# Products with zeros added in the head of a one-layer LSTM block, and three bias products moved

## What was changed

The products with zeros ahead of the bias products become eight instead of five. Three more are put after the first x tile is turned, and six more in the middle of `first_x_part`, ahead of `turn_x(1)`. Only gate c's bias is spread before the first x tile is turned; those of I, O and F are spread in `first_x_part`, each after one of the first three pieces of w_c. All products with zeros go to a bank (`Y_BANK`) that nothing reads at that time.

```diff
-        WARM_PRODUCTS = 5
+        WARM_PRODUCTS = 8
...
             def first_x_part():
...
                     if 0 < k:
                         wait_split(load, k - 1)
                         add_to(bank, hi[:, k - 1, :], w_lo[C][:, k - 1, :])
+                    if k < KC - 1:
+                        spread_bias(SPREAD_ORDER[k + 1])
                 pe.wait_ge(x_lo_ready, 1)
                 for k in range(KC):
                     if k == KC // 2:
+                        fill(6)
                         turn_x(1)
                     add_to(bank, lo[:, k, :], w_hi[C][:, k, :])
...
+            def fill(products):
+                for _ in range(products):
+                    blank_products(Y_BANK)
+
             def spread_bias(g):
...
             blank_products(C).then_inc(banks_opened, 1)
-            for _ in range(WARM_PRODUCTS):
-                blank_products(Y_BANK)
+            fill(WARM_PRODUCTS)
             pe.wait_ge(pick_ready, 1)
             pe.wait_ge(bias_hi_ready, 1)
             pe.wait_ge(bias_lo_ready, 1)
-            for g in SPREAD_ORDER:
-                spread_bias(g)
+            spread_bias(C)
             pe.wait_ge(ident_ready, 1)
             turn_first_x()
+            fill(3)
             first_x_part()
```

## What the kernel has to compute

```python
def reference(x, w, u, bias, w_freq_real, w_freq_imag, ffn_bias):
    def lstm(s, w, u, bias):                    # gates i, f, o (sigmoid), c (tanh)
        x_proj = einsum('sbi,ih->sbh', s, w) + bias
        # step: g = x_proj[t] + h_prev @ u; c = f*c_prev + i*cand; h = o*tanh(c)
        ...
    def ffn(s, real, imag, b):
        y_freq = einsum('bnd,do->bno', fft(s), real + 1j * imag)
        return real_part(ifft(y_freq)) + b
    x = x + layernorm(lstm(layernorm(x), w, u, bias))
    x = x + layernorm(ffn(layernorm(x), w_freq_real, w_freq_imag, ffn_bias))
    return x
```

## Baseline

| | us |
|---|---|
| median of 3 runs | 226.58 |
| lowest, highest run | 226.53, 251.66 |
| profiled execution, its own time | 227.26 |
| its span (slowest core, core 4) | 225.5 |
| PE busy | 211.0 (94%) |
| DVE busy | 142.5 (63%) |
| ACT busy | 93.4 (41%) |

### Profiler output for the unedited kernel

One profiled execution on the slowest core, in us unless ns is written; L12 is line 12 of the kernel. 1 busy time (PEld: TensorE's weight loads), 2 busy tenths in 40 slices (PEclk: granted clock), 3 DMA queues, 4 the chain that ended last, 5 costly groups with the idle time before them and its releaser, 6 DMA issues.

```text
span 225.5 us, 2760 instructions; the slowest of 8 cores (223.0 to 225.5 us)
## 1 busy us (share of the span) xinstructions
PE 211.0 (94%) x946; PEld 172.5 (76%) x946; DVE 142.5 (63%) x296; ACT 93.4 (41%) x152; POOL 34.8 (15%) x58
## 2 busy tenths in 40 slices
PE   5859999779999999999999999999999999999990
PEld 3537888768888888888888888888888888888880
DVE  3538785998898865790449625943593367126983
ACT  3639493846852228214632155016501651035051
POOL 4010000000022311313004200400040002001273
PEclk9755999999999999999999999999999999999998
DMA  5999999643201142146302360241025102300023
GB/s 110 215 313 335 326 316 336 179 176 81 89 0 47 46 132 57 47 141 158 124 0 85 114 169 9 90 154 35 0 79 168 36 3 93 96 0 0 0 93 140
DMA packets 20424, 25.89 MB, mean 115 GB/s; under 512 B 1973, under 2 KB 11445, under 8 KB 20154
## 3 DMA queue, kind: packets, MB, share of 16 engines
q1 hardware_dynamic: 20258, 25.58, 37.1%
q10 hardware_dynamic: 152, 0.14, 0.2%
HBM read 18.89 MB, written 6.82 MB: 114 GB/s over the span
## 4 chain that ended last, share of the span: by engine, by line
PE 83%; DMA 4%; DVE 4%; POOL 3%; ACT 1%; SPq 1%; issue 1%; POOLq 1%; DVEq 0%
PE psum L487 79%; DMA x_tile<-x 4%; POOL y_late L1320 1%; PE psum L559 1%; PE psum L454 1%; PE psum L561 1%; DVE u_lo_c L993 1%; SPq L397 1%; PE psum L560 1%; POOL y_rstd L1291 1%; DVE x_bn L934 1%; POOLq L101 1%; ACT u_hi_c L709 0%; POOL x_rstd L1291 0%; DVE rows L1127 0%
## 5 line engine op out<-in xcount | busy, mean ns | idle before, releaser
L1291 POOL TENSOR_TENSOR x_rstd<-x_ve,minus_half 128x1 f32<-128x1 f32 x16 | 13.7, 858 | 54.8 <-DVE x_ve L938 54.8
L1291 POOL TENSOR_TENSOR h_rstd<-h_ve,minus_half 128x1 f32<-128x1 f32 x8 | 4.8, 598 | 105.7 <-DVE h_ve L938 105.7
L984 DVE TENSOR_TENSOR left_lo<-xn,left_hi 128x512 fp32r<-128x512 f32 x6 | 4.1, 690 | 24.0 <-ACT left_hi L727 24.0
L735 ACT CAST left_hi<-gate_c 128x512 fp32r<-128x512 f32 x6 | 3.7, 622 | 32.4 <-DMA gate_c<-blocks_h 32.4
L768 ACT COPY psum<-bias_all 128x512 f32<-128x512 f32 x28 | 16.5, 591 | 0.9
L487 PE MATMUL psum<-w_hi,left_hi 128*128 128x512 f32 x60 | 16.6, 393 | 0.0
L487 PE MATMUL psum<-w_hi,left_lo 128*128 128x512 f32 x60 | 16.4, 391 | 0.0
L487 PE MATMUL psum<-w_lo,left_hi 128*128 128x512 f32 x60 | 16.2, 392 | 0.0
L487 PE MATMUL psum<-u_hi,left_hi 128*128 128x512 f32 x56 | 15.1, 392 | 0.0
L487 PE MATMUL psum<-u_lo,left_hi 128*128 128x512 f32 x56 | 15.1, 392 | 0.0
L487 PE MATMUL psum<-u_hi,left_lo 128*128 128x512 f32 x56 | 15.0, 390 | 0.0
(11 more groups left out here) (173 smaller groups left out, 494.4 us busy)
## 6 DMA issues: line engine op xcount, KB each, us to landing
w_lo_raw<-w SPq DMA_DIRECT2D x2, 1024.0 KB, 15.9
stage<-spectrum SPq DMA_DIRECT2D x2, 1024.0 KB, 18.7
u_lo_raw<-u SPq DMA_DIRECT2D x2, 1024.0 KB, 20.6
x_tile<-x SPq DMA_DIRECT2D x7, 256.0 KB, 4.7
xn<-blocks_x SPq DMA_DIRECT2D x24, 64.0 KB, 2.2
blocks_h<-gate_io SPq DMA_DIRECT2D x6, 256.0 KB, 2.0
gate_c<-blocks_h SPq DMA_DIRECT2D x24, 64.0 KB, 2.0
blocks_x<-xn SPq DMA_DIRECT2D x6, 256.0 KB, 2.0
```

The lines of the kernel that those rows point to most:

```text
L735: act.copy(*operand_views(left_hi[0], "h", t)).then_inc(h_hi_ready, 1)
L984: dve.tensor_sub(*lo_views(left_lo[side], left_hi[side], "x", t)).then_inc(x_lo_ready, 1)
L1291: pool.tensor_tensor(r[:, t, :], ve[:, t, :], minus_half[:], ALU.pow).then_inc(ready, 1)
```

## Measured

New time over old: 1.0111, so slower.

| | before | after |
|---|---|---|
| median, same chip, 6 runs each | 227.23 us | 229.62 us |
| ratio after / before, 95% interval | | 1.0111 [1.0086, 1.0136] |
| profiled execution, its own time | 227.26 us | 228.96 us |
| its span, slowest core | 225.5 us (core 4) | 227.2 us (core 7) |
| best core of that execution | 223.0 us | 224.7 us |

The kernel became 1.1% slower, 2.4 us by the medians. The prediction of 224.5 us, about 2 us less than before, with a range up to 226.2, was wrong in sign.

What follows compares the result with a forecast made beforehand. The prediction took the slowest core's clock, lost in PE's idle times in the head, as what the change could alter: 226.58 us less 2.4 for a held clock plus 0.3 for late fills, about 224.5 us, range 223.7 to 226.2.

Steps and rivals of the forecast that it cites:

- The prediction's sum: Whole kernel: 226.58 us, less 2.4 us for a held clock, plus 0.3 us for the late second turn, about 224.5 us.
- half a microsecond at the start: Start of the head: three more products, about 0.49 us each, end that late after the bias; w_c's last piece absorbs it.
- The gain of 2.4 us: Head: if all eight cores hold the clock, the slowest ends at 223.1 us as core 5 does, instead of 225.5.
- the price of the six products: Ahead of the second turn: six fills at 0.22 us take 1.3 us in a 0.97 us gap, about 0.3 us late.
- the prediction's sentence on a slower kernel: Ahead of the second turn: if the clock falls, six fills take 2.6 us, 1.6 us late, for 228.2 us.

## Review

### Why the prediction was wrong

**The main cause.** The change puts three pairs of bias products among the first products with w_c, on a TensorE that then has no idle time until the second x tile is turned (transposed), so the turn and all behind it come later. Moving the pairs alone, with no product with zeros added, took the kernel from 227.13 to 229.45 us (ratio 1.0097), as much as the whole change (1.0111). With the pairs put back and all twelve added products kept it was 226.96 us (ratio 0.9990). The start of the second turn went from 14.5 to 15.8 us on the eight cores to 17.3 to 17.8 us with the move alone. The mean span of the eight cores, over the executions that the ratios compare, says the same as the slowest core: 223.9 us before, 226.5 us with the move alone, 226.3 us after the change, 223.7 us with the pairs put back.

**What a moved pair costs.** At half pace, which is 0.43 us from one product of 512 columns to the next, two w_c products and one pair take 2.30 us (11.04 to 13.34 us on core 7 of the changed kernel), and two w_c products alone 0.86 us; so a pair costs 1.44 us there, three cost 4.3 us. (At full pace, in the run with ten products with zeros behind the first turn, the same cycle takes 1.32 us, 10.37 to 11.69 us on core 4; a pair then costs 0.86 us.) Ahead of the first turn, in a row, three pairs took 6 x 0.43 = 2.6 us. The difference is the changes between products of 4 rows and of 128, about 0.29 us each: (2.30 - 4 x 0.43) / 2. With all three pairs in one place the turn came at 16.2 to 16.9 us and the ratio was 1.0034; with one pair moved the turn stayed at 15.0 to 15.7 us and the ratio was 0.9986, since the wait of up to 1.96 us for the second x took it in. The Trainium skill, page "TensorEngine Tiling (Array Packing)", section "Key Properties", says that a change of tiling mode drains TensorE. Whether 4 rows count as another mode no run here shows; that a change of rows costs time the trace does.

**What the move frees is not used.** Ahead of the first turn the pairs filled a time in which TensorE had nothing else: the first rounded x is late because ScalarE makes it behind a bias copy, a seed and two roundings of w_c. With the pairs gone TensorE idled 1.63 to 2.48 us for it, and the w_c products began only about 1 us sooner on a core at half pace (9.28 instead of 10.31 us on core 1). In the whole change the wait was 1.05 to 1.63 us, although three products with zeros had been put there. The three more at the start held the bias pair of gate c back on core 7 alone, the slowest: it started 0.43 us behind its data, on the others 0.14 to 0.20 us, as before. On the mean of the cores ScalarE's copy of that pair began no later than before (6.28 against 6.48 us).

**The step that failed first: the sum had no term for the pairs.** The prediction's sum, 226.58 - 2.4 + 0.3 us, priced the products with zeros alone, and said that the wait for the last piece of w_c absorbs half a microsecond at the start. The three pairs, which the diff puts in the middle of the path, were not priced at all. They are 4.3 us of work at half pace against a wait of 0.3 to 2 us.

**The second: a clock of 1.00 was read as a core at full speed.** The gain of 2.4 us rested on core 5 of the kernel before, "whose clock held at 1.00". Its products started 0.43 us apart up to 13.2 us, the half-clock pace, under a granted clock of 1.00; only then did they come 0.23 us apart. It had lost no clock up to there because it had not come up yet. The Trainium skill, page "TensorE: Matmul & The Clock Gate", section "Wait — 56ns, not 53.3ns?", gives 426.7 ns from start to start for 512 columns on a cold array and 215.7 ns on a warm one; the traces agree with 0.43 us, and are near the other with 0.23 us. So the added products did not extend a state that held. In the traced execution of before three cores (0, 3 and 4) were at full pace in the first bias products and five were not; the three cores that ended first, 2, 5 and 6, were among the five. After the change all eight were at full pace by about 6 us, ahead of a stretch that has waits. All eight cores then lost it between 8.6 and 11.9 us: four within about 0.3 us of the end of the wait for the first rounded x, and four (0, 1, 2 and 4) only 2.8 to 3 us behind it, with TensorE busy in between. They worked at half clock to 18 or 20 us.

**The third: the price of the six products.** It was set at 1.3 us, 0.3 us of it late. They took 2.1 to 2.6 us, mostly at half clock (17.51 to 19.97 us on core 7), as the prediction's sentence on a slower kernel, 228.2 us, had it. That sentence named the direction, but not the cause: without the six the changed kernel took 229.86 us, no less. What they cost ahead of the turn, the stretches behind it gave back in that run's comparison.

**What was right.** A full clock behind the second turn is worth about what was said, 2.4 us: from there to the turn of h, the state of the first time step, it took 20.5 us on core 4 of before, at half clock, 18.7 us on core 5 of before, at full clock, and 17.9 us on core 7 after the change. That is 1.9 to 2.6 us, and the 0.7 us between the last two are not the clock's. And the clock does decide what the moved pairs cost. With ten products instead of three behind the first turn the kernel took 226.96 us, with the pairs where the change puts them; cores 2, 3 and 4, at full speed through the head, turned at 15.1 to 15.8 us and ended at 222.4 to 222.8 us. In the traced execution of before the best core took 223.0 us, but in the 19 compared with this run the best core took 222.2 us on average, so these are no faster than the good cores of before. But cores 5 and 7 ran the ten at half pace (4.1 us instead of 2.5), cores 0 and 6 lost their clock at about 13 us, and these four turned at 17.0 to 17.5 us; core 1 fell later. So the slowest core, 225.4 us, was where it had been before.

**Why a better head wins little.** The time is that of the slowest of eight cores, and a core can lose its clock a second time, in the feed-forward products, where the wait for the first low half of g is 1.8 us. There it costs 1.5 us (18.5 instead of 17.0 us from the turn of h to the first product with u_c, gate c's weights for h). Of the 2.3 us by which core 1 of before stood behind core 5, 1.5 came from there and not from the head, which the prediction had taken for the only source. Core 2 of before fell there too and still ended among the first, at 223.0 us, as its second turn came first of all, at 14.5 us: the spans do not measure the clock alone. With the pairs back and all twelve products, the three slowest cores were the three that fell there. Why all eight fell there in the traced execution without the six products, and none in that with them, stays open; with the pairs moved alone it was three.

### What to carry to other kernels

Work that fills an engine's idle time is known to be harmless only where it stands: before moving it between the pieces of a load, add up the whole chain up to the next wait at the slower clock, with the changes between shapes, and see how much that wait can take in. Products with zeros sized for full clock take almost twice as long where the engine is at half pace (ten took 2.5 and 4.1 us), so price them there. Read the clock from the distance between products of one shape, not from the clock column alone, and look for all stretches in which the slowest core differs from the best before a difference of spans is put down to one.

### What the runs showed of the hardware

- The granted clock can read 1.00 while TensorE has not come up to speed: from 6 to 13 us the 512-column products of core 5 of the kernel before started 0.43 us apart. With the pairs moved alone, core 1 went at that pace to 20 us.
- Going from products of 128 rows to 4 rows or back costs about 0.29 us at half pace: two w_c products and one bias pair in turn take 2.30 us, four of one kind 1.72 us. The rows of the weight loads on core 7 of the changed kernel show 0.65 us of idle time at each such change but the first. At full pace the cycle takes 1.32 us against 0.92 us.
- Products with zeros can hold a clock that is there: six cores were at full pace by 7 us in the run with ten behind the first turn, none of them lost it before 13 us and four kept it through the head, while with three behind the turn all eight lost it by 11.9 us. They do not bring it at a set time: after nine of them from 1.51 us on, core 4 was at full pace in the first bias products and core 5 of the same execution at half pace until about 11.4 us.
